# Ten of 32 weight chunks as three products of rounded halves, and the weights in a ring: a transformer block on one core

## The chip, the cores and the metric

One core of a Trainium2 chip runs the whole program. The metric is the device time of one execution in microseconds (us), the median over several runs; lower is better. PE is TensorE (matmuls), PEld its weight loads, DVE is VectorE, ACT is ScalarE, POOL is GpSimd, SP the engine that issues most DMAs.

## The reference

The input x has shape (8, 256, 128). The block is a post-norm transformer layer without learned norm weights:

```python
x = layernorm(x + attention(x))       # 16 heads of 8, window |i-j| <= 8, biases
W1 = compose(fc1_logits, fc1_A, fc1_B)   # 128 x 512
W2 = compose(fc2_logits, fc2_A, fc2_B)   # 512 x 128
x = layernorm(x + gelu(x @ W1) @ W2)
# compose: top_k with k = 32 of 32, w = softmax of the logits,
#          einsum('k,kir,kro->io', w, A, B), rank r = 64
```

Since all 32 primitives are selected, each composed weight is one matrix product over a contraction of 32 * 64 = 2048 rows, in which the rows of the narrow factor (128 columns) are weighted by the softmax and the wide factor has 512 columns.

## The kernel before

All arithmetic is on one core; five engines run their own lists of instructions, written out by hand, and meet through semaphores. There is no planner: the order in the lists is the order of the work.

**Composing the weights.** The 2 * 2048 contraction rows are cut into 32 chunks of 128 rows (`CH` = 16 for W1, then 16 for W2). A chunk is 128 x 640 f32, 320 KB: 128 narrow columns and 512 wide ones. `load_chunk` (SP, L225 to L229) brings it to its own place in `parts`; a chunk's load waits until the chunk two before it has landed, so that two are under way (`chunk_loaded`, one semaphore for even chunks and one for odd). Between the chunks SP also issues the loads of the images, transposed (`xT`, L219) and not (`xr`, L223). `scale_pair` (POOL, L715 to L721) weights the narrow columns of two chunks in one instruction, in place. `compose` (PE, L340 to L351) multiplies a chunk as one f32 matmul of 128 x 128 weights and 512 columns into one PSUM bank, `w_ps`. In the trace such a matmul shows as two MATMUL and two LDWEIGHTS instructions. After chunk 15 ACT copies W1 out, rounded to fp32r (L513, `w1h`), and DVE makes the remainder `w1l` (L656); chunk 16 overwrites the bank and waits for that. After chunk 31 ACT copies W2 out (L526).

**The loop over images.** PE's loop (L390 onward; b = 0 to 6) does, for each image: `scores(b + 1)` (L294, L299), `project_out(b - 1)` (L327), one chunk, the first half of `attend(b)` (L316), one chunk, `turn_x1(b - 2)` (L337), the second half of `attend(b)`, one chunk, `values(b + 1)` (L281), one chunk, `project(b + 3)` (L268, L269). Loops 1 to 6 thus compose chunks 8 to 31, four in each; chunks 0 to 7 are composed before loop 1. The places of the four chunks in a loop are called first to fourth here.

**ACT's loop** (L509 to L523; its round b runs beside PE's loop b) does: in round 3 first the copy of W1; `place_q(b + 2)` (four instructions, L468, after both halves of the scores); the exponentials of the first half (L488); `place_k(b + 2)` (L474), for which PE's `turn_x1(b - 2)` waits; `copy_x1T(b - 2)` (L492), which waits for `turn_x1(b - 2)`; the exponentials of the second half; `place_v(b + 1)` (four instructions, L481), for which the next `project_out` waits.

**DVE's loop** (L650 to L669) does: `normalise(b - 1)` (L589, L591, L598), in round 3 the remainder of W1, `shift` of each half of the scores (L575, L577), `add_residual(b - 1)` (L607, L611), two transposes of the probabilities `turn_p` (L583), `moments(b - 1)` (L616) and `split_x1T(b - 2)` (L621).

**POOL's loop** (L752 to L759) does: `bias_x(b + 1)` (L726), two `scale_pair` and `normalise_z(b - 1)` (L734 to L741). After the loops come the two feed-forward products for groups of 512 tokens: `ff_in` (L359, L360, L361) makes three fp32r products of rounded halves, each 128 x 128 weights and 512 columns, and `ff_out` (L366, L372) the second matrix.

Of the kernel before, what the change touches and what calls it, by code (L numbers as in the profile page):

```python
# [6 lines left out]
F32R = mybir.dt.float32r  # L7
# [19 lines left out]
NP, R = 32, 64  # L27
CH = NP * R // P
PAIR = 2
PAIRS = 2 * CH // PAIR  # L30
WARM = 6
KK = P // R
# [5 lines left out]


FIRST_CHUNKS = 3  # L40


C_BQKV, C_QM, C_LG, C_END = 0, 3, 7, 7 + 2 * NP
# [3 lines left out]
def block_kernel(nc, x, xt, w_qk_t, small, v_masks, late, weights, out):  # L47
# [4 lines left out]
    with ExitStack() as ctx:  # L52
# [47 lines left out]
        lsum = sb("lsum", [P, 2])  # L100
        linv = sb("linv", [P, 2])
        wcol = sb("wcol", [P, 2 * CH])
        parts = sb("parts", [P, 2 * CH, D + F])
        w1h = sb("w1h", [P, F], F32R)
        w1l = sb("w1l", [P, F], F32R)
        w2t = sb("w2t", [P, F])
# [38 lines left out]
        late_loaded = sem("late_loaded")  # L145
        xT_loaded = [sem(f"xT_loaded{b}") for b in range(B)]
        xr_loaded = [sem(f"xr_loaded{b}") for b in range(B)]
        chunk_loaded = [sem(f"chunk_loaded{n}") for n in range(PAIR)]
        stored = [sem(f"stored{n}") for n in range(2)]

        warm_made = sem("warm_made")
# [39 lines left out]
        x1T_copied = sem("x1T_copied")  # L191
        x1T_split = sem("x1T_split")

        composed = sem("composed")
        w1_copied = sem("w1_copied")
        w1_split = sem("w1_split")
        w2t_copied = sem("w2t_copied")
# [12 lines left out]

        block = ctx.enter_context(nc.Block())

        @block.sync
        def _(sp):
            sp.dma_start(wqkT[:, :, :], w_qk_t.rearrange("d (n m) -> d n m", n=2)).then_inc(wqk_loaded, 16)
            sp.dma_start(v_masks_sb[:, :], v_masks).then_inc(v_masks_loaded, 16)

            def load_xT(b):
                sp.dma_start(xT[:, b, HALO:HALO + S], xt[:, b, :]).then_inc(xT_loaded[b], 16)  # L219

            def load_xr(b):
                ts = slice(b * TILES, (b + 1) * TILES)
                sp.dma_start(xr[:, ts, :], x_v[:, ts, :]).then_inc(xr_loaded[b], 16)  # L223

            def load_chunk(c):  # L225

                if c >= PAIR:
                    sp.wait_ge(chunk_loaded[c % PAIR], 16 * (c // PAIR))
                sp.dma_start(parts[:, c, :], weights_v[:, c, :]).then_inc(chunk_loaded[c % PAIR], 16)  # L229

            load_xT(1)
            load_chunk(0)
            load_chunk(1)
# [12 lines left out]
            g = GROUPS - 1  # L246
            for tiles in LAST:
                a, e = tiles[0], tiles[-1] + 1
                sp.wait_ge(yo_made, GT * g + e)
                sp.dma_start(out_v[:, g * GT + a:g * GT + e, :], yo[:, g % 2, a:e, :]).then_inc(stored[g % 2], 16)  # L250
            sp.wait_ge(stored[0], 16 * GROUPS // 2)
            sp.wait_ge(stored[1], 16 * (GROUPS // 2 - 1 + len(LAST)))

        @block.tensor
        def _(pe):
# [83 lines left out]

            def compose(count):  # L340
                for c in range(done_chunks[0], done_chunks[0] + count):
                    if c % PAIR == 0:

                        pe.wait_ge(nar_scaled, c // PAIR + 1)
                    if c == CH:
                        pe.wait_ge(w1_split, 1)
                    mm = pe.matmul(w_ps, parts[:, c, 0:D], parts[:, c, D:], start=(c % CH == 0), stop=(c % CH == CH - 1),  # L347
                                   skip_group_check=True)
                    if c % CH == CH - 1:
                        mm.then_inc(composed, 1)  # L350
                done_chunks[0] += count  # L351

            def ff_in(g, i):
# [101 lines left out]
        def _(act):  # L455
# [29 lines left out]
            def exponentials(b, n):  # L485
                act.wait_ge(shifted, 2 * b + n + 1)
                p = pr[:, 2 * n:2 * n + 2, :, 0:KW].rearrange("p c m k -> p (c m) k")
                act.activation(p, p, ACT.Exp).then_inc(exp_done, 1)  # L488

            def copy_x1T(b):  # L490
                act.wait_ge(x1_turned, b + 1)
                act.activation(x1h[:, b * S:(b + 1) * S], xt_ps, ACT.Copy).then_inc(x1T_copied, 1)  # L492
# [16 lines left out]
            for b in range(-1, B - 1):  # L509

                if b == 3:
                    act.wait_ge(composed, 1)
                    act.activation(w1h[:, :], w_ps, ACT.Copy).then_inc(w1_copied, 1)  # L513
                if b + 2 < B:
                    place_q(b + 2)
# [2 lines left out]
                    place_k(b + 2)  # L518
                if b >= 2:
                    copy_x1T(b - 2)  # L520
                exponentials(b + 1, 1)
                if b >= 0:
                    place_v(b + 1)  # L523

            act.wait_ge(composed, 2)
            act.activation(w2t[:, :], w_ps, ACT.Copy).then_inc(w2t_copied, 1)  # L526
            gelu(0, 0)
            gelu(0, 1)
# [174 lines left out]
        def _(pool):  # L703
# [10 lines left out]

            def scale_pair(i):  # L715
                cs = slice(i * PAIR, (i + 1) * PAIR)
                for n in range(PAIR):
                    pool.wait_ge(chunk_loaded[n], 16 * (i + 1))
                pool.tensor_tensor(parts[:, cs, 0:D], parts[:, cs, 0:D],  # L719
                                   wcol[:, cs].unsqueeze(2).broadcast_to([P, PAIR, D]),  # L720
                                   ALU.mult).then_inc(nar_scaled, 1)  # L721

            def bias_x(b):
                pool.wait_ge(xr_loaded[b], 16)
# [27 lines left out]
            for b in range(B):  # L752
                if b + 1 < B:
                    bias_x(b + 1)
                for i in (2 * b + 4, 2 * b + 5):
                    if i < PAIRS:
                        scale_pair(i)
                if b >= 1:
                    normalise_z(b - 1)  # L759
            normalise_z(B - 1)  # L760
# [65 lines left out]
```

## Time and profile before

| what | value |
|---|---|
| runs of the kernel before | 123.64, 124.48, 125.18 us; median 124.48 |
| the profiled execution | 124.21 us, of which the span from the first to the last instruction is 122.4 |
| mean granted TensorE clock in it | 0.987 of full speed |
| busy: PE, DVE, ACT, POOL | 113.5, 86.3, 61.4, 40.4 us |

The profile is one execution. Its page has the busy time of each engine, the span in 40 slices, the chain of work that ended last, and the costliest groups of instructions. The chain tells which engine set the end at each moment; an engine can be busy most of the time and not be on it. A timeline row has start, duration, engine, line, operation, tiles, a count where several instructions are merged, and in brackets the engine's idle time just before and what ended it.

### The profile page before, as it was taken

The page shows a single profiled execution, that of the slowest core. Times are in us where ns is not written, and L with a number is a line of the kernel's source. Part 1 is how long each engine was busy: PE and PEld are TensorE (multiplying, and loading weights), DVE is VectorE, ACT ScalarE, POOL GpSimd, SP SyncE. Part 2 cuts the span into 40 slices and gives each one's busy share as a digit, 9 for nine tenths or more (in the row PEclk, how much of TensorE's full clock was granted, in tenths as well). Part 3 has the DMA queues.
Part 4 walks back from the last instruction along what each step waited for, and adds up shares of the span by engine and source line. Part 5 has one row for each costly group of instructions (what it writes and reads, how often), then busy time and mean ns, then how long its engine had stood idle before and what let it go on. Part 6 is the DMA issues. An engine that isn't in the chain of part 4 may idle for free.

```text
span 122.4 us, 5577 instructions
## 1 busy us (share of the span) xinstructions
PE 113.5 (93%) x2476; PEld 80.6 (66%) x2476; DVE 86.3 (71%) x203; ACT 61.4 (50%) x118; POOL 40.4 (33%) x74
## 2 busy tenths in 40 slices
PE   6799799999999999999999999999999999999920
PEld 2377285477658467647765845665699988898920
DVE  4242998954994998899499499689955174636691
ACT  3292927553672856855466294514785134524200
POOL 8310133304209348208404701700606611120250
PEclk9999999999999999999999999999999999999995
DMA  3877687687577678658661000000000001102033
GB/s 70 273 251 233 183 241 235 187 241 211 164 226 234 182 230 213 183 141 244 193 176 58 5 0 5 5 0 5 5 5 0 0 5 47 38 26 62 1 85 86
DMA packets 10679, 14.55 MB, mean 119 GB/s; under 512 B 1056, under 2 KB 6560, under 8 KB 10656
## 3 DMA queue, kind: packets, MB, share of 16 engines
q1 hardware_dynamic: 10224, 13.84, 38.8%
q8 instruction: 19, 0.31, 1.1%
q10 hardware_dynamic: 432, 0.36, 1.1%
q14 instruction: 4, 0.03, 0.1%
HBM read 13.15 MB, written 1.05 MB: 116 GB/s over the span
## 4 chain that ended last, share of the span: by engine, by line
PE 81%; DMA 9%; DVE 2%; SPq 2%; issue 2%; POOL 1%; POOLq 1%; ACT 1%; ACTq 0%
PE ps L347 25%; PE ps L316 10%; PE ps L299 10%; PE ps L366 9%; DMA parts<-in_weights 9%; PE ps L281 5%; PE ps L327 4%; PE ps L359 3%; PE ps L360 3%; PE ps L361 3%; PE ps L268 2%; PE ps L269 2%; PE ps L337 2%; PE ps L372 2%; PE ps L294 2%
## 5 line engine op out<-in xcount | busy, mean ns | idle before, releaser
L347 PE MATMUL ps<-parts 128*128 128x512 f32 x64 | 34.9, 632 | 0.9 <-POOL parts L719 0.9
L468 ACT ACTIVATE qx<-ps,bqm,small_sb 128x256 f32<-128x256 f32 x32 | 15.4, 563 | 17.9 <-PE ps L299 15.5
L575 DVE TENSOR_REDUCE top<-ps 128x16 f32<-128x768 f32 x16 | 15.2, 949 | 13.0 <-PE ps L299 13.0
L583 DVE STREAM_TRANSPOSE pT<-pr 128x1024 f32<-128x1024 f32 x16 | 19.6, 1230 | 0.0
L719 POOL TENSOR_TENSOR parts<-parts,wcol 128x256 f32<-128x256 f32 x16 | 9.8, 613 | 26.2 <-DMA parts<-in_weights 23.4
L488 ACT ACTIVATE pr<-pr 128x768 f32<-128x768 f32 x16 | 13.5, 844 | 9.1 <-DVE pr L577 9.1
L481 ACT ACTIVATE vx<-ps 32x288 f32<-32x288 f32 x32 | 13.6, 424 | 7.3 <-PE ps L281 6.7
L316 PEld LDWEIGHTS ps<-vx,pT 128*32 128x32 f32 x1024 | 11.9, 111 | 7.8 <-issue 7.7
L577 DVE TENSOR_TENSOR pr<-ps,top 128x768 f32<-128x768 f32 x16 | 15.3, 957 | 0.6
L299 PEld LDWEIGHTS ps<-kx,qx 32*128 32x128 f32 x512 | 15.5, 188 | 0.0
L299 PE MATMUL ps<-kx,qx 32*128 32x48 f32 x512 | 15.1, 266 | 0.0
L316 PE MATMUL ps<-vx,pT 128*32 128x36 f32 x1024 | 13.7, 202 | 0.0
L499 ACT ACTIVATE hT<-ps 128x512 f32<-128x512 f32 x16 | 9.2, 599 | 7.5 <-PE ps L361 6.8
L347 PEld LDWEIGHTS ps<-parts 128*128 128x128 f32 x64 | 9.7, 189 | 3.7 <-POOL parts L719 1.7
L366 PEld LDWEIGHTS ps<-w,hT 128*128 128x128 f32 x96 | 11.3, 192 | 1.0 <-ACT hT L499 0.7
L366 PE MATMUL ps<-w,hT 128*128 128x128 f32 x96 | 11.6, 276 | 0.3 <-ACT hT L499 0.3
L734 POOL TENSOR_TENSOR rstd<-mv,epsc 128x2 f32<-128x2 f32 x8 | 1.6, 196 | 29.1 <-DVE mv L616 29.1
L281 PEld LDWEIGHTS ps<-v_masks_sb,xT 128*32 128x32 f32 x576 | 6.2, 116 | 6.5 <-issue 6.5
L281 PE MATMUL ps<-v_masks_sb,xT 128*32 128x32 f32 x576 | 7.2, 204 | 0.5 <-issue 0.5
L492 ACT ACTIVATE x1h<-ps 128x256 fp32r<-128x256 f32 x8 | 3.1, 383 | 8.7 <-PE ps L337 8.7
L767 POOL TENSOR_TENSOR rstd<-veps,halfc 128x4 f32<-128x4 f32 x3 | 3.0, 1007 | 13.4 <-DVE veps L625 13.4
L359 PE MATMUL ps<-x1h,w1h 128*128 128x512 f32 x16 | 7.2, 452 | 0.0
(78 smaller groups left out, 147.9 us busy)
## 6 DMA issues: line engine op xcount, KB each, us to landing
parts<-in_weights SPq DMA_DIRECT2D x32, 320.0 KB, 3.7
xr<-in_x SPq DMA_DIRECT2D x8, 128.0 KB, 4.3
xT<-in_x_t SPq DMA_DIRECT2D x7, 128.0 KB, 3.9
out<-yo SPq DMA_DIRECT2D x3, 256.0 KB, 2.3
v_masks_sb<-in_v_masks SPq DMA_DIRECT2D x1, 200.0 KB, 4.0
late_sb<-in_late ACTq DMA_DIRECT2D x1, 192.0 KB, 5.3
xT<-in_x_t ACTq DMA_DIRECT2D x1, 128.0 KB, 3.8
wqkT<-in_w_qk_t SPq DMA_DIRECT2D x1, 128.0 KB, 3.6
```

What stands on the lines that cost most here:

```text
L281: mm = pe.matmul(v_ps[QB * u:QB * (u + 1), m * NQ * HD:(m + 1) * NQ * HD], xT[:, b, m * QB:(m + 1) * QB], wvT[:, u, :], start=True, stop=True)
L299: mm = pe.matmul(s_ps[:, j, m * KW:(m + 1) * KW], qx[r, m, :, :], kx[r, m * QB:m * QB + KW], start=False, stop=(m == BLOCKS - 1), skip_gro ...
L316: mm = pe.matmul(o, pT[:, b % 2, j, m, w, :], vx[:, b % 2, m + w, j, :, :], start=(w == 0), stop=(w == 1))
L347: mm = pe.matmul(w_ps, parts[:, c, 0:D], parts[:, c, D:], start=(c % CH == 0), stop=(c % CH == CH - 1), skip_group_check=True)
L359: pe.matmul(h_ps[i], w1h[:, f], x1h[:, tokens], start=True, stop=False)
L366: mm = pe.matmul(ff_ps[:, t * D:(t + 1) * D], hT[:, i, t * P:(t + 1) * P], w2[:, i, :], start=(i == 0 and t == 0), stop=(i == FI - 1), ski ...
L468: act.activation(qx[:, :, u, :], q_ps(b).rearrange("p (m q) -> p m q", q=QB), ACT.Identity, bias=bqm[:, u:u + 1], scale=qm[:, u:u + 1]).th ...
L481: act.activation(vx[r, b % 2, :, :, u, 0:HD], v_ps[r, :].rearrange("p (m j d) -> p m j d", m=NWIN, j=NQ), ACT.Copy).then_inc(v_placed, 1)
L488: act.activation(p, p, ACT.Exp).then_inc(exp_done, 1)
L575: dve.tensor_reduce(t3, s4, AX.X, ALU.max).then_inc(max_found, 1)
L577: dve.tensor_tensor(pr[:, 2 * n:2 * n + 2, :, 0:KW], s4, t3.unsqueeze(3).broadcast_to([P, 2, BLOCKS, KW]), ALU.subtract).then_inc(shifted, 1)
L583: dve.transpose(pT[:, b % 2, 2 * n:2 * n + 2, :, :, :].rearrange("p c m w q -> p (c m w q)"), pr[:, 2 * n:2 * n + 2, :, :].rearrange("p c ...
```

## The change

It touches composing and its loads alone.

1. `parts` becomes a ring of 16 chunks instead of 32 places; chunk c from 16 on waits until chunk c - 16 is composed. Three loads instead of two may be under way, with three semaphores.
2. Pairs 7, 9, 11, 13 and 15, that is chunks 14, 15, 18, 19, 22, 23, 26, 27, 30 and 31, are "split". Each of these ten is composed by three fp32r matmuls of 128 x 128 weights and 512 columns (high x high, high x low, low x high) in place of one f32 matmul. In PE's loops 2 to 6 they are the third and the fourth chunk.
3. ACT makes the high side of a split chunk in `round_chunk`: a copy of the wide 512 columns to fp32r, the weighted narrow 128 columns (Identity with a scale per partition), and their copy to fp32r. It does so one image ahead, in its rounds 1 to 5: the first chunk of the two before the second exponentials, the other one after them.
4. POOL makes the low side in `split_chunk`: the wide and the narrow remainder, two subtractions, in rounds 1 to 5, after its remaining `scale_pair` and ahead of `normalise_z`. Five `scale_pair` go. The halves have four buffers in turn.
5. Every composed chunk counts up `chunk_done`, which also replaces the semaphore `composed`.

```diff
+RING = 16
+UNDER_WAY = 3
+SPLIT_PAIRS = [i for i in range(7, PAIRS) if i % 2]
+HALVES = 4
...
-        parts = sb("parts", [P, 2 * CH, D + F])
+        parts = sb("parts", [P, RING, D + F])
...
+        def chunk_in(eng, c):
+            eng.wait_ge(chunk_loaded[c % UNDER_WAY], 16 * (c // UNDER_WAY + 1))
+
+        split = [c for i in SPLIT_PAIRS for c in range(i * PAIR, (i + 1) * PAIR)]
...
-                if c >= PAIR:
-                    sp.wait_ge(chunk_loaded[c % PAIR], 16 * (c // PAIR))
-                sp.dma_start(parts[:, c, :], weights_v[:, c, :]).then_inc(chunk_loaded[c % PAIR], 16)
+                if c >= UNDER_WAY:
+                    sp.wait_ge(chunk_loaded[c % UNDER_WAY], 16 * (c // UNDER_WAY))
+                if c >= RING:
+                    sp.wait_ge(chunk_done, c - RING + 1)
+                sp.dma_start(parts[:, c % RING, :], weights_v[:, c, :]).then_inc(chunk_loaded[c % UNDER_WAY], 16)
...
+                    if c in split:
+                        k = split.index(c)
+                        n = k % HALVES
+                        pe.wait_ge(wide_low, k + 1)
+                        pe.wait_ge(narrow_low, k + 1)
+                        pe.matmul(w_ps, narh[:, n, :], widh[:, n, :], start=start, stop=False, skip_group_check=True)
+                        pe.matmul(w_ps, narh[:, n, :], widl[:, n, :], start=False, stop=False, skip_group_check=True)
+                        mm = pe.matmul(w_ps, narl[:, n, :], widh[:, n, :], start=False, stop=stop,
+                                       skip_group_check=True)
...
+            def round_chunk(k):
+                c, n = split[k], k % HALVES
+                chunk_in(act, c)
+                act.wait_ge(wcol_made, 1)
+                if k >= HALVES:
+                    act.wait_ge(chunk_done, split[k - HALVES] + 1)
+                act.activation(widh[:, n, :], parts[:, c % RING, D:], ACT.Copy).then_inc(wide_high, 1)
+                act.activation(narw[:, n, :], parts[:, c % RING, 0:D], ACT.Identity,
+                               scale=wcol[:, c:c + 1]).then_inc(narrow_weighted, 1)
+                act.wait_ge(narrow_weighted, k + 1)
+                act.activation(narh[:, n, :], narw[:, n, :], ACT.Copy).then_inc(narrow_high, 1)
...
+                halves = [k for k, c in enumerate(split) if c // 4 == b + 2]
+                for k in halves[0:1]:
+                    round_chunk(k)
                 exponentials(b + 1, 1)
+                for k in halves[1:]:
+                    round_chunk(k)
...
+            def split_chunk(k):
+                c, n = split[k], k % HALVES
+                pool.wait_ge(wide_high, k + 1)
+                pool.tensor_tensor(widl[:, n, :], parts[:, c % RING, D:], widh[:, n, :],
+                                   ALU.subtract).then_inc(wide_low, 1)
+                pool.wait_ge(narrow_high, k + 1)
+                pool.tensor_tensor(narl[:, n, :], narw[:, n, :], narh[:, n, :],
+                                   ALU.subtract).then_inc(narrow_low, 1)
...
-                    if i < PAIRS:
+                    if i < PAIRS and i not in SPLIT_PAIRS:
                         scale_pair(i)
+                for k, c in enumerate(split):
+                    if c // 4 == b + 2:
+                        split_chunk(k)
```

## Rows read from the trace of the kernel before

**Rows 1.** The page: busy time by engine, and the chain that ended last.

```profile
PE 113.5 (93%) x2476; PEld 80.6 (66%) x2476; DVE 86.3 (71%) x203; ACT 61.4 (50%) x118; POOL 40.4 (33%) x74
...
PE 81%; DMA 9%; DVE 2%; SPq 2%; issue 2%; POOL 1%; POOLq 1%; ACT 1%; ACTq 0%
```

**Rows 2.** The chain in order of time, PE's loop 2: start, us, what.

```profile
37.16 0.27 PE ps L294 x4
...
39.80 0.86 PE ps L347 x2
...
43.68 1.05 PE ps L347 x2
...
47.41 0.27 PE ps L294 x4
```

**Rows 3.** The chain: three fp32r products of 512 columns behind one another.

```profile
97.33 0.24 PE ps L359
...
97.80 0.23 PE ps L361
```

**Rows 4.** Groups by line and form, PEld: count, busy us, mean ns of one.

```profile
L360 PEld LDWEIGHTS ps<-x1l,w1h 128*128 128x128 f32 x16 | 3.0, 190 | 0.6 <-issue 0.2
```

**Rows 5.** Timeline of the start, 7 to 17 us.

```profile
7.74 0.34 SPq L229 DMA_DIRECT2D parts<-in_weights  x1
...
11.88 1.98 PE L347 MATMUL ps<-parts 128*128 128x512 f32 x4
...
14.08 0.61 POOL L719 TENSOR_TENSOR parts<-parts,wcol 128x256 f32<-128x256 f32 x1 [4.65 <-DMA parts<-in_weights]
...
14.74 1.13 PE L347 MATMUL ps<-parts 128*128 128x512 f32 x2 [0.88 <-POOL parts L719]
...
14.91 0.96 DVE L577 TENSOR_TENSOR pr<-ps,top 128x768 f32<-128x768 f32 x1
...
16.89 0.34 PE L294 MATMUL ps<-band_bf,pick_bf 32*128 32x384 bf16 x4
```

**Rows 6.** Groups by line and form, ACT and POOL: count, busy us, mean ns of one.

```profile
L488 ACT ACTIVATE pr<-pr 128x768 f32<-128x768 f32 x16 | 13.5, 844 | 9.1 <-DVE pr L577 9.1
...
L726 POOL TENSOR_TENSOR xr<-xr,row_bias 128x256 f32<-128x256 f32 x8 | 5.8, 727 | 2.7 <-DVE row_bias L664 2.7
...
L474 ACT ACTIVATE kx<-ps,small_sb 128x256 f32<-128x256 f32 x7 | 3.2, 457 | 0.0
...
L513 ACT ACTIVATE w1h<-ps 128x512 fp32r<-128x512 f32 x1 | 0.6, 597 | 0.0
```

**Rows 7.** Timeline of ACT's round 2 and the start of round 3.

```profile
42.44 0.20 PEld L337 LDWEIGHTS ps<-late_sb,x 128*128 128x128 f32 x2 [0.76 <-ACT kx L474]
...
42.91 0.38 ACT L492 ACTIVATE x1h<-ps 128x256 fp32r<-128x256 f32 x1 [0.53 <-PE ps L337]
...
45.53 1.78 ACT L481 ACTIVATE vx<-ps 32x288 f32<-32x288 f32 x4 [0.81 <-PE ps L281]
...
47.96 0.69 DVE L656 TENSOR_TENSOR w1l<-ps,w1h 128x512 fp32r<-128x512 f32 x1 [0.19 <-ACT w1h L513]
...
49.33 0.71 PE L327 MATMUL ps<-late_sb,cT 128*128 128x128 f32 x4
49.45 0.96 DVE L575 TENSOR_REDUCE top<-ps 128x16 f32<-128x768 f32 x1 [0.79 <-PE ps L299]
```

**Rows 8.** Timeline of POOL, the wait for chunks 14 and 15, and normalise_z(1).

```profile
36.72 0.61 POOL L719 TENSOR_TENSOR parts<-parts,wcol 128x256 f32<-128x256 f32 x1 [3.09 <-DMA parts<-in_weights]
...
46.92 0.61 POOL L741 TENSOR_TENSOR x<-x,rstd 128x256 f32<-128x256 f32 x1
```

**Rows 9.** Timeline of PE's loop 6: DVE from the last scores to cT.

```profile
80.07 0.96 DVE L575 TENSOR_REDUCE top<-ps 128x16 f32<-128x768 f32 x1 [1.51 <-PE ps L299]
...
88.19 0.45 DVE L598 STREAM_TRANSPOSE cT<-cx 128x256 f32<-128x256 f32 x1
...
88.75 0.52 PEld L327 LDWEIGHTS ps<-late_sb,cT 128*128 128x128 f32 x4 [0.53 <-issue]
```

More of the change, by code:

```diff
@@ L102, in block_kernel @@
         wcol = sb("wcol", [P, 2 * CH])
-        parts = sb("parts", [P, 2 * CH, D + F])
+        parts = sb("parts", [P, RING, D + F])
+        narw = sb("narw", [P, HALVES, D])
+        narh = sb("narh", [P, HALVES, D], F32R)
+        narl = sb("narl", [P, HALVES, D], F32R)
+        widh = sb("widh", [P, HALVES, F], F32R)
+        widl = sb("widl", [P, HALVES, F], F32R)
         w1h = sb("w1h", [P, F], F32R)
@@ L147, in block_kernel @@
         xr_loaded = [sem(f"xr_loaded{b}") for b in range(B)]
-        chunk_loaded = [sem(f"chunk_loaded{n}") for n in range(PAIR)]
+        chunk_loaded = [sem(f"chunk_loaded{n}") for n in range(UNDER_WAY)]
         stored = [sem(f"stored{n}") for n in range(2)]
@@ L192, in block_kernel @@
         x1T_split = sem("x1T_split")
-        composed = sem("composed")
+        wide_high = sem("wide_high")
+        narrow_weighted = sem("narrow_weighted")
+        narrow_high = sem("narrow_high")
+        wide_low = sem("wide_low")
+        narrow_low = sem("narrow_low")
+        chunk_done = sem("chunk_done")
         w1_copied = sem("w1_copied")
@@ L341, in compose @@
                 for c in range(done_chunks[0], done_chunks[0] + count):
-                    if c % PAIR == 0:
-                        pe.wait_ge(nar_scaled, c // PAIR + 1)
+                    start, stop = c % CH == 0, c % CH == CH - 1
                     if c == CH:
                         pe.wait_ge(w1_split, 1)
[L347 to L350, printed above, removed]
+                    if c in split:
[7 more added lines that the diff above has]
+                                       skip_group_check=True)
+                    else:
+                        i = c // PAIR
+                        pe.wait_ge(nar_scaled, i + 1 - sum(p < i for p in SPLIT_PAIRS))
+                        mm = pe.matmul(w_ps, parts[:, c % RING, 0:D], parts[:, c % RING, D:], start=start, stop=stop,
+                                       skip_group_check=True)
+                    mm.then_inc(chunk_done, 1)
                 done_chunks[0] += count
@@ L511, in _ @@
                 if b == 3:
-                    act.wait_ge(composed, 1)
+                    act.wait_ge(chunk_done, CH)
                     act.activation(w1h[:, :], w_ps, ACT.Copy).then_inc(w1_copied, 1)
@@ L520, in _ @@
                     copy_x1T(b - 2)
+                halves = [k for k, c in enumerate(split) if c // 4 == b + 2]
+                for k in halves[0:1]:
+                    round_chunk(k)
                 exponentials(b + 1, 1)
+                for k in halves[1:]:
+                    round_chunk(k)
                 if b >= 0:
                     place_v(b + 1)
-            act.wait_ge(composed, 2)
+            act.wait_ge(chunk_done, 2 * CH)
             act.activation(w2t[:, :], w_ps, ACT.Copy).then_inc(w2t_copied, 1)
@@ L716, in scale_pair @@
                 cs = slice(i * PAIR, (i + 1) * PAIR)
-                for n in range(PAIR):
-                    pool.wait_ge(chunk_loaded[n], 16 * (i + 1))
-                pool.tensor_tensor(parts[:, cs, 0:D], parts[:, cs, 0:D],
+                for c in range(i * PAIR, (i + 1) * PAIR):
+                    chunk_in(pool, c)
+                r = slice(i * PAIR % RING, i * PAIR % RING + PAIR)
+                pool.tensor_tensor(parts[:, r, 0:D], parts[:, r, 0:D],
                                    wcol[:, cs].unsqueeze(2).broadcast_to([P, PAIR, D]),
                                    ALU.mult).then_inc(nar_scaled, 1)
+            def split_chunk(k):
[6 more added lines that the diff above has]
+                                   ALU.subtract).then_inc(narrow_low, 1)
             def bias_x(b):
```

## The prediction, made before the changed kernel was run

> **What bounds the kernel now.** I read the page's busy line and its chain first: PE is busy 113.5 of 122.4 us and is 81% of the chain that ended last, the loads 9% [rows 1]. So the end is set by PE nearly throughout, and by the first loads; an edit counts if it shortens PE's list, or if it makes PE wait. The chain in order of time then gives PE's loops. Loop 2 lasts from 37.16 to 47.41, 10.25 us, with no step between that is not PE [rows 2]. The change must therefore be priced in three places: the start, PE's third and fourth chunks of loops 2 to 6, and the room that ACT and DVE have within a loop of 10.25 us.
>
> **PE: the ten chunks.** An f32 chunk costs 1.05 us as third and fourth of a loop, but 0.86 behind `project_out` [rows 2]. The 0.2 between them is the load of full 128-column weights behind the matmuls on 32-column tiles, which can't be hidden; it belongs to the place, not to the product. 0.86 is four passes of 0.214. An fp32r product of the same shape, behind another, costs 0.235: from 97.33 to 97.80 are two [rows 3]. Three are 0.70, and in these places the same 0.2 comes on top: 0.90 against 1.05, a saving of 0.15 for each chunk. It is not 0.35, which the bare products would say. Bounds: 0 (the 0.2 grows with three loads) and 0.35 (it vanishes). Ten chunks: 1.5 us.
>
> A rule of the Trainium skill speaks against this step. Its row first: the load of an fp32r product lasts 190 ns [rows 4], yet the products follow each other every 235 [rows 3], so the load lies beside the product before. "TensorE: Matmul & The Clock Gate", section "Part 3: Packing small matmuls — row/col tiling", says that a weight load overlaps with matmuls in flight only when their row groups differ; here they are the same, and each product would pay its load as well. By that a split chunk would cost more than the f32 one; the trace contradicts it, and the sum goes by the trace. What it would give is a rival below.
>
> Not all ten savings reach the end. In loop 6, the last, DVE works without a pause from the last scores (80.07) to cT (88.19 + 0.45 = 88.64), and PE's `project_out` starts at 88.75 behind that [rows 9]. There DVE is as late as PE, so the two chunks of loop 6 save nothing: 8 x 0.15 = 1.2 us. In the other loops the same DVE work (8.6 us) has a loop of 9.9 around it, a little over 1 us of room.
>
> **The start.** Scores of image 0 end at 11.88, then PE composes chunks 0 and 1 and stands still for 0.88 until 14.74, because POOL weights chunks 2 and 3 only at 14.08, having waited 4.65 for their loads [rows 5]. Chunk 2 was issued at 7.74, when chunk 0 had landed [rows 5]. With three under way, chunk 2 goes out at once behind the loads ahead of it on SP, and chunk 3 at about 7.7 in its stead. The same bytes stand ahead of chunk 3, but the queue no longer pauses; I estimate its landing at 12.3 to 13.2, hence the weighted pair at 12.9 to 13.8, before PE wants it at 13.86. Then PE goes on until the next scores, which wait for DVE's shift, done at 14.91 + 0.96 = 15.87 [rows 5]; PE began them at 16.89 [rows 5] and would be there at 16.0. So nearly the whole 0.88 is won. Bounds: 0 (three loads share what two had) and 0.9.
>
> **ACT: rounding.** From SBUF no Copy to fp32r stands in the trace. The nearest rows: 512 columns with Copy 0.597, 256 with a pointer for the bias 0.457, 768 from SBUF 0.844; 256 with Copy 0.38 [rows 6, 7]. Along 0.38 and 0.597 (0.84 ns for a column), 128 columns are 0.28; a pointer adds 0.07. So wide 0.60, narrow 0.35, its copy 0.28: 1.23, and I take 1.25 with the wait between the last two, less an overlap. Lower bound 0.95, all overlapped; upper 1.8, if each costs as the next wider row (0.844, 0.457, 0.38) and the wait 0.1. Ten: 12.5 us on an engine busy for 61.4, in its rounds 1 to 5.
>
> Where it lies decides. In round 2 `copy_x1T` ends at 43.29, `place_v` starts at 45.53 and ends at 47.31 [rows 7]. New, leaving the gain of the start aside: rounding 43.29 to 44.54, exponentials to 45.38, rounding to 46.63, `place_v` to 48.40. PE's next `project_out` needs `place_v`; it stood at 49.33 and comes at 49.03 when the two chunks are shorter: 0.6 of room. The scores end after that, so `place_q` isn't late. Behind the rounding on ACT wait the second exponentials; DVE's second `turn_p` and `normalise` end some 0.1 later, inside DVE's room. In ordinary rounds the cover holds.
>
> In round 3 it does not. There the copy of W1 comes first: 48.40 to 49.0, then DVE's remainder, 0.69 [rows 7], to 49.7, before the shift, which stood at 49.45 [rows 7] and would be at 49.15. DVE starts 0.55 late, the exponentials and `place_k` with it, and `turn_x1` waits for `place_k` with almost no room: in loop 2 its weights load at 42.44, released by L474 [rows 7]. Chunk 16 also waits for the remainder, 0.2. Together I take a stall of 0.45 us, once; bounds 0 and 1.5 (rounding at 1.8).
>
> **POOL.** A wide remainder has two full inputs: twice the 256 columns of L726 at 0.727 [rows 6], at most 1.45, and about 1.25 if a fixed part is in it; the narrow one 0.4. Two chunks: 3.3 us per round, against one `scale_pair` of 0.61 that goes. POOL now waits for ACT, and `normalise_z` is queued behind. In round 2 it ended at 46.92 + 0.61 = 47.53 [rows 8]; new, the second wide remainder starts at 46.0, `normalise_z` at 47.7, its end is at 50.0. `turn_x1` of the next loop needs it some 5 us into the loop, at 52.4. Cost nothing; if that cover went, it would be the excess over those 2.4.
>
> **Ring and loads.** Chunk 31 waits until chunk 15 is composed, before 47.41 [rows 2], and is wanted after 80 [rows 9]: a wait in the ring costs nothing, and behind it on SP stand only loads wanted later still. But ACT now needs chunks 14 and 15 an image earlier than PE did: one round of 10.25 ahead of 43.29 and 45.38, that is at 33.0 and 35.1, and 0.9 less with the gain of the start; both had landed only at 36.72 [rows 8]. The third load under way has to bring chunk 15 forward by 2.5 us, in some 20 us of a queue that no longer pauses; I expect it. If not, ACT's round 1 runs up to 2 us late, and 0.3 to 0.6 us of that reach PE.
>
> **The sum.** Against the profiled execution: 124.21 - 1.2 - 0.88 + 0.45 = 122.6. The median of the runs is 0.27 higher, so the same sum from there is 122.8; I forecast 122.6. About 2% (2.5 us) is what a measurement of this kernel can tell from no change.
>
> **The rivals.**
> - *All of it arrives.* The rounding is short enough (under 1.05 us) that round 3 stalls nothing, and part of the 0.2 behind the tiles goes: 8 x 0.2 + 0.9 = 2.5, time 121.7. For it speaks that two of the three instructions wait for nothing before them on ACT and may overlap; against it, that the narrow copy waits for its predecessor, and that DVE's chain of rows 9 holds loop 6.
> - *The start gives nothing.* Loads are limited by bandwidth, chunk 3 lands at 13.9 as before, chunk 15 late: 124.2 - 1.2 + 0.45 = 123.4, and up to 123.9 with the delay in round 1. Against: the queue waits for landings now.
> - *ACT becomes the bound, slower than before.* At 1.8 us a rounding, `place_v` ends 1.1 later than in my sum, 0.5 beyond the 0.6 of room: 0.5 behind each of rounds 3, 4 and 5, and 1.1 more at the head of round 3. 122.6 + 1.5 + 1.1 = 125.2. It decides above about 1.7 us, where the stalls equal the 2.1 won. For it: no row has these instructions from SBUF; against: a line through the rows gives 1.25.
> - *Loads aren't hidden*, the mechanism behind the page's rule: three times 0.214 + 0.19, and 0.2, are 1.41 a chunk, 0.36 more than f32; ten are 3.6, less the start: 126.9. Rows 3 and 4 speak against it.
>
> **How the numbers follow.** Forecast 0.42; all arrives 0.24; start gives nothing 0.17; ACT bound 0.12; loads not hidden 0.02; something unseen and slower 0.03. The range leaves out the last three and the far end of the second: 121.1 to 124.8. Faster by over 2% is under 122.0: the second case and a little of the first, 0.27. Slower by over 2% is above 127: 0.04. The rest, 0.69, is within 2%.
>
> **What would show it.** Right: the products of a split chunk follow at 0.235, the chain's PE steps from the chunk's begin to the next tile operation are 0.90; no idle PE at 14; PE's loops 4 and 5 last 9.95; loop 3 longer, with PE idle before `turn_x1` or chunk 16; behind loop 6 PE idle 0.3 to 0.4 before `project_out`. Wrong: rounding far from 1.25, PE waiting for `place_v` in every loop, POOL's `normalise_z` releasing PE, or ACT waiting for chunk 14.

## The result and the profile after

| | before | after |
|---|---|---|
| median of the runs of one series, us | 124.23 (123.39 to 126.25, 11 runs) | 122.98 (121.19 to 123.67, 11 runs) |
| ratio | | 0.9865, 95% interval 0.9821 to 0.9909 |
| profiled execution, its span | 124.21, 122.4 | 121.19, 119.4 |

The change makes the kernel 1.35% faster; 122.6 was forecast. Here and below a ratio leaves out the runs that took over 1.5% more than the fastest of their kernel, in one experiment nine of twelve, so it can stand up to 0.014 below the quotient of two medians. The page after the change, busy time and chain:

```profile
PE 111.0 (93%) x2486; PEld 81.8 (69%) x2486; DVE 86.2 (72%) x203; ACT 71.8 (60%) x148; POOL 54.2 (45%) x89
...
PE 82%; DVE 8%; DMA 3%; issue 3%; POOLq 1%; ACT 1%; POOL 0%; ACTq 0%
```

Against [rows 1], PE still sets the end. ACT gained 10.4 us and POOL 13.8, and their shares of the chain did not rise. DMA fell from 9% of it to 3%: that is the start. DVE rose from 2 to 8%: the chain now runs through it in loop 6. "Issue", time in which the engine on the chain waits for nothing that the profile shows, rose from 2 to 3%. Only a part of that is PE's, four pauses of together 1.0 us where before had one of 0.48, and these pauses are what the study turned on.

Where the time went is best seen by PE's stages. Each number is the time from one start of the scores to the next (the last but one to `project_out`), read from the chain and the timeline of PE:

| stage | before | after | difference |
|---|---|---|---|
| span's start to scores of image 0 | 9.79 | 8.04 | -1.75 |
| to scores of image 1 (the start) | 7.09 | 6.03 | -1.06 |
| loop 0 | 10.29 | 10.29 | 0 |
| loop 1 (no split chunk) | 9.92 | 10.22 | +0.30 |
| loops 2 and 3 | 10.25, 10.27 | 10.26, 10.28 | 0 |
| loops 4 and 5 | 10.27, 10.09 | 9.96, 9.82 | -0.31, -0.27 |
| loop 6, to `project_out` | 10.82 | 10.82 | 0 |
| the rest | 33.64 | 33.62 | 0 |

The first line is not the change's. PE's list up to the scores of image 0 is the same in both kernels, but the full clock, the upper of its two levels, was granted at 10.04 in the one execution and at 6.33 in the other. The second product of `project`, the same in every image, took 0.85 us at 5.38 and 0.43 at 7.68, behind the grant at 6.33. The number of loads does not decide it: with two under way it was granted at 6.95 in another profile below, with three at 10.06 and 10.52 in two others. Of the 3.1 us between the two spans, 1.75 belong to that, and the runs indeed show a median gap of only 1.25.

Of the other lines, some are as forecast. The chain in loop 4 shows a third chunk between the attend and the next operation on tiles:

```profile
60.94 0.80 PE ps L339 x51
61.73 0.43 PE ps L373
62.17 0.23 PE ps L374
62.40 0.23 PE ps L375
62.63 0.76 PE ps L304 x55
```

0.43 + 0.23 + 0.23 is 0.89, where [rows 2] had 1.05; the 0.2 behind the tiles is in the 0.43. At the start the timeline has no idle time left, six matmuls in one piece where [rows 5] had 0.88 between four and two:

```profile
10.03 2.94 PE L381 MATMUL ps<-parts 128*128 128x512 f32 x6
...
11.18 0.61 POOL L771 TENSOR_TENSOR parts<-parts,wcol 128x256 f32<-128x256 f32 x1 [2.23 <-DMA parts<-in_weights]
```

Loops 1 to 3 are not as forecast, and the round in which a stall was expected is not either. Loops 2 and 3 show it between 41 and 50 us. The chain there:

```profile
41.17 0.43 PE ps L373
41.60 0.23 PE ps L374
41.83 0.24 PE ps L375
42.07 0.49 PE ps L304 x38
42.56 0.15 issue
42.71 0.46 PE ps L304 x29
...
48.41 0.28 PE ps L339 x12
48.69 0.15 issue
48.84 0.75 PE ps L339 x42
49.58 1.05 PE ps L381 x2
```

The values of loop 2 take from 42.07 to 42.71 + 0.46 = 43.17, 1.10; in loop 4 they took 0.76 (62.63 to 63.39). The attend of loop 3 takes 1.17 instead of 0.80. A third pause of 0.18 stands ahead of the projection of loop 1, at 33.45. Each costs 0.3 to 0.4 with what is slow beside it, as much as a loop's two split chunks win (2 x 0.16). One such pause, 0.48 at 76.28, stood in the chain of before.

The experiments ask, in this order: what the loads alone give and whether they bring the pauses; how much room the rounding has; what the pauses are; and what the split is worth once they are out of the way. Each gives two numbers: the ratio to the kernel before, on the same chip, and what the profile's stages show.

### The profile page after: what moved, and what is told of

It reads as the page before. It is cut to its first block, busy times and chain, and to the rows that moved or that the text cites. A ratio compares the mean times of both kernels' runs of the same rounds, so it can differ in the third digit from the quotient of the medians.

```text
span 119.4 us, 5673 instructions
## 1 busy us (share of the span) xinstructions
PE 111.0 (93%) x2486; PEld 81.8 (69%) x2486; DVE 86.2 (72%) x203; ACT 71.8 (60%) x148; POOL 54.2 (45%) x89
## 3 DMA queue, kind: packets, MB, share of 16 engines
HBM read 13.15 MB, written 1.05 MB: 119 GB/s over the span
## 4 chain that ended last, share of the span: by engine, by line
PE 82%; DVE 8%; DMA 3%; issue 3%; POOLq 1%; ACT 1%; POOL 0%; ACTq 0%
PE ps L381 16%; PE ps L322 12%; PE ps L339 9%; PE ps L399 9%; PE ps L304 5%; PE ps L291 4%; PE ps L350 4%; PE ps L292 3%; PE ps L373 3%; DMA xT<-in_x_t 3%; PE ps L392 3%; PE ps L394 3%; PE ps L393 3%; DVE pT L634 2%; PE ps L317 2%
## 5 line engine op out<-in xcount | busy, mean ns | idle before, releaser
L381 PE MATMUL ps<-parts 128*128 128x512 f32 x44 | 23.4, 626 | 0.0
L778 POOL TENSOR_TENSOR widl<-parts,widh 128x512 fp32r<-128x512 f32 x10 | 12.9, 1287 | 16.5 <-ACT widh L529 16.5
L771 POOL TENSOR_TENSOR parts<-parts,wcol 128x256 f32<-128x256 f32 x11 | 6.7, 615 | 12.3 <-DMA parts<-in_weights 9.5
L381 PEld LDWEIGHTS ps<-parts 128*128 128x128 f32 x44 | 6.7, 189 | 2.2 <-issue 1.0
L787 POOL TENSOR_TENSOR xr<-xr,row_bias 128x256 f32<-128x256 f32 x8 | 5.8, 728 | 3.6 <-DVE row_bias L715 3.6
```

The costliest lines, as they stand in the source:

```text
L381: mm = pe.matmul(w_ps, parts[:, c % RING, 0:D], parts[:, c % RING, D:], start=start, stop=stop, skip_group_check=True)
L778: pool.tensor_tensor(widl[:, n, :], parts[:, c % RING, D:], widh[:, n, :], ALU.subtract).then_inc(wide_low, 1)
```

## The experiments

**The loads alone.** The kernel before, with three loads under way and nothing else of the change:

```diff
+UNDER_WAY = 3
...
-                if c >= PAIR:
-                    sp.wait_ge(chunk_loaded[c % PAIR], 16 * (c // PAIR))
...
+                if c >= UNDER_WAY:
+                    sp.wait_ge(chunk_loaded[c % UNDER_WAY], 16 * (c // UNDER_WAY))
...
```

> The kernel before with three chunk loads under way, no ring and no split. Theory A (the third load takes away the stall of the start, and it is the heavier load traffic that delays the fetch of PE's instructions): PE's idle 0.88 us before chunk 2 is gone, the time is 0.6 to 1.0 us under before (ratio 0.992 to 0.995), and PE shows pauses of 0.15 to 0.35 us that wait for nothing shown, inside the matmuls on small tiles, before the last chunk has landed at about 55 us. Rival B (the pauses come from PE's longer list with the three products): the same gain at the start, and no such pause before 55 us.

Ratio 0.9885 (0.9805 to 0.9964). PE has no idle time before chunk 2, and from the scores of image 0 to those of image 1 are 6.04 us (8.30 to 14.34) where before had 7.09. So the start is worth the 0.88 forecast and a little more, by the loads alone. Loops 1 to 4 last 10.34, 10.25, 10.27, 10.27; two pauses, 0.14 at 33.88 and 0.44 at 74.17, none in loops 2 and 3. The third load by itself does not bring those. The longer loop 1 does come without the split: 10.34 here, 10.22 in the changed kernel, 9.92 before.

**The split with two loads under way.** The changed kernel, its third load taken back:

```diff
-                if c >= UNDER_WAY:
-                    sp.wait_ge(chunk_loaded[c % UNDER_WAY], 16 * (c // UNDER_WAY))
+                if c >= PAIR:
+                    e = c - PAIR
+                    sp.wait_ge(chunk_loaded[e % UNDER_WAY], 16 * (e // UNDER_WAY + 1))
```

> The changed kernel with two loads under way throughout, ring, rounding and three products kept. Theory A: PE's idle of 0.9 us at chunk 2 is back, no pauses during the loads, so loops 3 and 4 last 9.95 us instead of 10.27; ACT's round 1 waits for chunks 14 and 15, and a stall of 0.3 to 0.6 us reaches PE at the head of loop 2. Time 0.3 to 1.0 us under before (ratio 0.992 to 0.998). Rival B: pauses of 0.3 us in loops 2 and 3 as in the changed kernel; time equal to before or above.

Ratio 0.9976 (0.9917 to 1.0035): the gain is gone. The timeline of this run, ACT and PE (125.84 us, while the twelve runs went from 122.47 to 126.43, so the sizes are those of a long one):

```profile
14.26 1.13 PE L382 MATMUL ps<-parts 128*128 128x512 f32 x2 [2.06 <-POOL parts L772]
...
35.04 0.63 ACT L530 ACTIVATE widh<-parts 128x512 fp32r<-128x512 f32 x1 [3.05 <-DMA parts<-in_weights]
...
39.94 0.68 PE L351 MATMUL ps<-late_sb,cT 128*128 128x128 f32 x4 [1.31 <-ACT vx L515]
```

ACT stands 3.05 for chunk 14 and drags `place_v` behind it, for which PE's `project_out` waits 1.31. The prediction priced this loss of cover at 0.3 to 0.6; here it is over twice that. The third load is thus no extra: the split, which reads its chunks an image earlier, needs it. Pauses remain (45.74, 56.65, 77.52), so they don't come from the third load.

**The rounding made longer.** The wide copy is made twice:

```diff
+        wide_again = sb("wide_again", [P, F], F32R)
...
+                act.activation(wide_again[:, :], parts[:, c % RING, D:], ACT.Copy)
```

> The changed kernel with the wide copy to fp32r made twice on ACT (once into a buffer that nobody reads), so a rounding costs 1.75 us instead of 1.17. Theory (ACT has room in the ordinary rounds and little at the head of round 3): W1's remainder ends about 1.1 us later, loop 3 is 0.6 to 1.1 us longer, the other loops 0 to 0.3 each, together 0.8 to 2.0 us over the changed kernel (ratio to before 0.993 to 1.003). Rival (ACT is nowhere near the bound): within 0.3 us of the changed kernel, ratio 0.984 to 0.990.

Ratio 0.9967 (0.9917 to 1.0017), about 1% above the changed kernel's. The extra copy measured 620 ns, which makes a rounding 1.75 us, just above the 1.7 at which the prediction let ACT become the bound. The ratio fits that by its number, but ACT did not become the bound: loop 4 lasts 9.94, as in the changed kernel (9.96). Round 3, with the copy of W1, is the tight place, and its timeline shows how tight:

```profile
48.84 0.60 ACT L560 ACTIVATE w1h<-ps 128x512 fp32r<-128x512 f32 x1
49.40 0.71 PE L351 MATMUL ps<-late_sb,cT 128*128 128x128 f32 x4
49.47 0.69 DVE L709 TENSOR_TENSOR w1l<-ps,w1h 128x512 fp32r<-128x512 f32 x1 [1.53 <-ACT w1h L560]
...
50.08 0.95 DVE L628 TENSOR_REDUCE top<-ps 128x16 f32<-128x768 f32 x1
```

DVE's shift begins 0.7 behind `project_out`. PE stands 0.10 ahead of chunk 16 and 0.16 ahead of `turn_x1`, and loop 3 lasts 10.49, 0.55 more than loop 4. The rest of this execution's loss stands in its start (1.87 idle before chunk 2, long before the first rounding), in loop 1 (10.93, with a pause of 0.89) and in pauses of 0.43 and 0.68. No run shows how much of it the copy causes.

**Two loads again from chunk 16 on.** It parts the start from the traffic behind it:

```diff
-                    sp.wait_ge(chunk_loaded[c % UNDER_WAY], 16 * (c // UNDER_WAY))
+                    e = c - (PAIR if c >= 16 else UNDER_WAY)
+                    sp.wait_ge(chunk_loaded[e % UNDER_WAY], 16 * (e // UNDER_WAY + 1))
```

> The changed kernel with three loads under way up to chunk 15 and two from chunk 16 on. Theory A: the gain of the start stays (no idle before chunk 2), chunks 14 and 15 land in time, and the pauses after 35 us in loops 2 and 3 are gone, so these loops last 9.95 us; 0.5 to 0.7 us under the changed kernel (ratio to before 0.979 to 0.984). Rival B: pauses as in the changed kernel, ratio 0.986.

Ratio 0.9816 (0.9762 to 0.9871). The start stays without idle time; pauses of 0.71 at 44.07 and 0.73 at 74.96 stay as well. The one of loop 3 did not come (9.94). A third load is thus not needed for a pause, nor is any load: the one near 75 us comes when the last chunk has long landed (58.8 here). Loads can still lengthen one, as the packets below show.

**What the pauses have in common.** Counting PE's recorded instructions from the first (matmuls, weight loads and some 80 for semaphores), the pauses of all runs, those below included, stand at a few counts: 705, 961, 1473, 1985, 2241, 2497 and 3777, each give or take one. All are 193 and a multiple of 256. (Idle times of 0.1 to 0.16 ahead of `turn_x1` in loop 3, at other counts, are no such pauses: there PE waits for `place_k`.) The page has a queue for instructions with 19 packets:

```profile
q8 instruction: 19, 0.31, 1.1%
```

0.31 MB in 19 packets are 16 KB each, and PE has 2 x 2486 + 80 = 5052 recorded instructions, 19 times 256 and a rest. So I read a packet as PE's next 256 instructions, and a pause as PE at the end of one block with the next not yet there. The number of packets bears that out: it is 19 in every profile whose list has 5022 to 5056 instructions and 20 in those with 5058 to 5088, and the twentieth place, 193 + 19 x 256 = 5057, lies just inside a list of 5058. The times of single packets, from the records of that queue:

```
run      packet lands at   PE goes on at   between
before   75.28             76.76           1.48
after    41.39             42.71           1.32
after    47.37             48.84           1.47
after    72.44             73.77           1.33
e2       45.27             46.69           1.42
e4       43.42             44.78           1.36
e8       33.42             34.77           1.35
```

In all 34 pauses of 0.1 us or more in the fourteen profiles PE goes on 1.2 to 1.6 after the packet lands, and at none of the other 222 such places behind the first does it pass sooner than 1.2. Ahead of a pause the packet sets out 0.6 to 3.1 after PE has entered the block before, and takes 0.9 to 2.0 (over all packets up to 2.25 while chunks are loading, 1.47 at most afterwards), so a block that PE runs through quickly meets the end first. The second attend (128 instructions in 0.80), a chunk (4 in 1.05) and the values (144 in 0.76) are 276 instructions in 2.6 us, while the scores take 128 in 1.7; the split makes the same stretch 0.16 shorter. Three theories can be told apart: the place in PE's list (a count), the loads (already against), or a place in the work.

**The list moved by 36.** The warm-up in 24 matmuls of 128 columns instead of 6 of 512, the same columns in all:

```diff
-WARM = 6
+WARM = 24
+WARM_COLS = 128
...
-                pe.matmul(ps[:, 0, :], warm_in[:, 0:P], warm_in[:, :], start=True, stop=True)
+                pe.matmul(ps[:, 0, 0:WARM_COLS], warm_in[:, 0:P], warm_in[:, 0:WARM_COLS], start=True, stop=True)
```

> The changed kernel with the same 3072 warm-up columns cut into 24 matmuls of 128 instead of 6 of 512, so that PE's list holds 36 recorded instructions more ahead of the work. Theory C (PE's instructions come in blocks of 256, one 16384-byte packet each, and PE stands still at a block's boundary when it has used the block up faster than the next one was fetched): the boundaries move by 36, the pauses at recorded instructions 1985, 2241 and 3778 of the changed kernel are gone from those places, none over 0.3 us in loops 2 to 5, the sum of the pauses falls by 0.5 to 1.2 us; loop 5 lasts 9.4 us. Ratio to before 0.976 to 0.982. Rival D (a pause belongs to the place in the work: the matmuls on small tiles behind the split chunks): pauses in values of loops 2 and 5 as before, ratio 0.986.

Ratio 0.9869 (0.9787 to 0.9950). The pauses keep their counts (1474, 1985, 2498, 3778) and so move against the work. PE's timeline in loop 5, first of the changed kernel, where the pause comes behind 60 of the 72 values:

```profile
72.52 0.73 PE L304 MATMUL ps<-v_masks_sb,xT 128*32 128x32 f32 x60
73.77 0.32 PE L304 MATMUL ps<-v_masks_sb,xT 128*32 128x32 f32 x12 [0.52 <-issue]
```

and of this run, where it comes behind 42:

```profile
74.62 0.58 PE L305 MATMUL ps<-v_masks_sb,xT 128*32 128x32 f32 x42
76.32 0.45 PE L305 MATMUL ps<-v_masks_sb,xT 128*32 128x32 f32 x30 [1.12 <-issue]
```

18 matmuls and their 18 loads earlier: 36 instructions. The place is shown: it goes by the count, not by the work. The sizes that I expected were missed: the pauses sum to 2.25 us, more than the changed kernel's 1.0, where a fall of 0.5 to 1.2 was expected.

**The list moved by 20** (16 warm-up matmuls of 192 columns, edited as above):

> The same with 16 matmuls of 192 columns: 20 instructions more. Theory C: no pause in values of loop 5, but new long ones where two halves of attend now fall into one block: 1.0 to 1.6 us near the end of loop 1 and 0.9 to 1.3 us in loop 3; sum of the pauses 0.3 to 1.2 us over the changed kernel, ratio to before 0.988 to 0.998. Rival D: as the changed kernel, 0.986.

Ratio 0.9996 (0.9952 to 1.0040). The pause at the end of loop 1 is there, 1.13 long:

```profile
33.02 0.76 PE L305 MATMUL ps<-v_masks_sb,xT 128*32 128x32 f32 x65
34.91 0.27 PE L305 MATMUL ps<-v_masks_sb,xT 128*32 128x32 f32 x7 [1.13 <-issue]
```

and loop 1 lasts 11.33. The one in loop 3 did not come, and loop 5, for which none was expected, has 0.60 at 75.42. So a boundary's count says where a pause can be, not that it is there or how long.

**A longer warm-up.** The next two are about the first stage: 24 warm-up matmuls of 176 columns, in the changed kernel and in the one before.

> The changed kernel with 24 warm-up matmuls of 176 columns: the list moved by 36 as in the first of these runs, and the warm-up about 0.9 us longer, so that PE does not stand still before the first projection. Theory (the idle time there decides when the full clock is granted: idle 0.16 us went with 4.8 us, 0.25 with 6.3 to 7.1, 0.7 with 10.0): the full clock comes before 6.5 us in the profile, the scores of image 0 start at 7.5 to 8.2 us, and slow starts no longer occur among the runs; 0.5 to 1.2 us under the first of these runs in the median, ratio to before 0.966 to 0.976. Rival (the clock at the start is chance that the warm-up doesn't reach, or the later start of the projection eats it): within 0.3 us of the first of these runs.

> The kernel before with the same 24 warm-up matmuls of 176 columns. Theory: the full clock before 6.5 us, but PE then waits for chunks 2 and 3, which land no earlier: its idle time there grows from 0.88 to 2 us or more, so little of the earlier clock arrives: ratio to before 0.985 to 0.998. Rival: the whole gain of the clock arrives without the third load, ratio 0.980 to 0.986.

Ratios 0.9855 (0.9765 to 0.9944) and 0.9964 (0.9918 to 1.0011). The full clock is granted at 4.77 and 5.47, and the scores of image 0 stand at 7.89 in both, as expected. But PE then arrives before the loads: 0.59 and 1.94 idle before chunk 2. The first ratio is that of the shorter warm-up (0.9869), so the gain of 0.5 to 1.2 us did not come. This is the timeline of the second of the two, where [rows 5] had 0.88:

```profile
13.80 1.12 PE L348 MATMUL ps<-parts 128*128 128x512 f32 x2 [1.94 <-POOL parts L720]
```

In this one the scores of image 0 come 1.90 earlier than before and those of image 1 only 0.94 (15.95): half of the earlier clock is given back at the next load, and loop 1, with a pause of 0.64, takes most of the rest.

**The dense stretch drawn apart.** In the changed kernel, PE composes the fourth chunk before the values, so the two blocks of small instructions no longer stand one chunk apart, and the long products come together:

```diff
                 attend(b, 1)
-                compose(1)
+                compose(2)
                 values(b + 1)
-                compose(1)
```

> The changed kernel with the fourth chunk of each loop composed ahead of values instead of behind it. The densest 256 recorded instructions of PE's list, the second half of attend and most of values, then have two chunks between them instead of one and take about 3.3 us instead of 2.5. Theory (PE waits where a block of 256 instructions is used up in less time than its successor takes, 3 to 4.5 us from one boundary to the end of the next fetch): fewer and shorter pauses in values, their sum in loops 1 to 5 under 0.7 us, loops 2 to 5 at 9.9 to 10.1; 0.3 to 1.0 us under the changed kernel, ratio to before 0.978 to 0.984. Rival (the fetch is so irregular that the order hardly matters): pauses of 0.3 us and more remain in two or more loops, ratio 0.985 to 0.990.

Ratio 0.9803 (0.9742 to 0.9865), 121.98 us. Its chain in loop 2:

```profile
42.50 0.43 PE ps L373
42.93 0.23 PE ps L374
43.16 0.24 PE ps L375
43.40 0.23 PE ps L373
43.63 0.23 PE ps L374
43.86 0.23 PE ps L375
44.09 0.76 PE ps L304 x54
44.85 0.63 PE ps L291 x2
```

The values take 0.76, and loops 1 to 4 last 9.95, 9.93, 10.07, 9.94. The order itself saves nothing in an ordinary loop: the second chunk loses its 0.2 behind the tiles, and the projection, now behind the values, has it instead (0.63 where 0.43 stood). In loop 5, where no projection follows, this profile has it won. At the counts two pauses are left, 0.11 at 34.86 (1473) and 0.56 at 74.67 (3777, in loop 5). Beside the ratio of the changed kernel (0.9821 to 0.9909) the gain is 0.6%, and the intervals overlap by a little; the stages are what shows it.

**Two steps further.** With that order, SP issues chunk 2 straight behind chunk 1 and each later `xr` one chunk later; then also two more warm-up matmuls (`WARM = 8`):

```diff
+            load_chunk(2)
...
-            for c in range(2, 2 * CH):
+            for c in range(3, 2 * CH):
-                if c % 4 == 2 and c // 4 + 1 < B:
+                if c % 4 == 3 and c // 4 + 1 < B:
```

> The previous kernel, and SP issues chunk 2 right behind chunk 1 and chunk 3 ahead of xr of image 1 (each xr one chunk later). Theory: chunk 3 lands about 0.5 us sooner, so PE's idle time before chunk 2 (0 to 1.9 us in the profiles so far) falls by up to 0.5 us; ratio 0.002 to 0.004 under the previous one. Rival: the queue's bandwidth is full, no difference.

> The previous kernel with 8 warm-up matmuls of 512 columns instead of 6. Theory: no idle time at 4 us, the full clock at 4.7 to 5.5 us as in the two runs with a longer warm-up, scores of image 0 at 7.7 to 8.2 us, and with chunk 3 earlier a part of that arrives: 0.2 to 0.8 us under the previous one in the median. Rival: PE only waits longer for chunk 2, within 0.2 us of the previous one.

Ratios 0.9733 (0.9659 to 0.9807) and 0.9794 (0.9739 to 0.9849); medians 122.25 and 121.56. In the first, PE has no idle time before chunk 2, but pauses of 0.60, 0.89 and 0.25; in the second the clock is up at 5.85 and 1.70 stand idle before chunk 2. Loops 2 to 4 have no pause in either and last 9.93 to 10.14, so what the order gives there is seen three times. Three intervals overlap, and the medians (121.98, 122.25, 121.56) order the three otherwise than the ratios: which is best stays open.

**The order without the split.** The kernel before, with three loads and the order of the run above:

> The kernel before with three loads under way and the fourth chunk ahead of values, but no split: all 32 chunks as f32. Theory (with the pauses out of the way a split chunk saves 0.15 to 0.17 us, so the ten are worth 1.2 us in loops 2 to 5): loops 2 to 4 last 10.20 to 10.35 us where the version with split chunks in this order has 9.93 to 10.07; 0.8 to 1.4 us slower than that version, ratio to before 0.986 to 0.993. Rival (order and loads give the whole gain, the split nothing that arrives): ratio 0.978 to 0.983, loops at 9.9 to 10.1.

Ratio 0.9895 (0.9840 to 0.9950). There is hardly a pause (0.34 at 35.41), and loops 2 to 4 last 10.25, 10.27, 10.27. The chain of its loop 2, two f32 chunks in a row, 1.91 where the split pair has 1.59 (42.50 to 44.09):

```profile
43.29 1.91 PE ps L348 x4
45.21 0.76 PE ps L282 x54
45.97 0.63 PE ps L269 x2
```

So with the same order and without pauses the split is worth 0.32, 0.20 and 0.33 in loops 2 to 4 (10.25, 10.27, 10.27 against 9.93, 10.07, 9.94), close to the 0.15 forecast for each chunk; the two ratios differ by 0.009, 1.1 us, though their intervals overlap.

## Why the prediction came out right, and where its steps did not

The time, its sign and its size came out as forecast: 122.98 against 122.6, inside the range. Step by step:

- **A chunk for 0.90, a saving of 0.15.** Right: 0.89, and the 0.2 behind the tiles stayed. The loads of the three products lie beside the products, which follow every 0.23 while one load lasts 0.19, as [rows 3, 4] had it.
- **The start, 0.88.** Right: the stage fell by 1.06, and the loads alone give it. The landing was mis-sized on the safe side: POOL had chunks 2 and 3 weighted at 11.8, where the sum had 12.9 to 13.8. Nor is it steady: that weighting starts at 11.0 to 13.0 in the eleven profiles with three loads and at 13.1 to 14.1 in the three with two, and a PE that comes early still waits (1.87 with the rounding made longer).
- **Loop 6 saves nothing.** Right. PE's `project_out` waits for DVE's cT behind the last loop; the list of waits after the change has it, with its total, count and longest:

```profile
PE ps L350 <- DVE cT L649: 0.5, 1, 0.5
```

- **POOL hidden, chunks 14 and 15 in time.** Right. A wide remainder took 1.29 us and a narrow one 0.46. `normalise_z` ends at 47.27, before the loop that uses it. Chunk 15 landed at 29.43 and ACT wanted it at 31.9. With two loads, where that cover goes, PE waited 1.31, not 0.3 to 0.6.
- **Round 3 stalls PE by 0.45.** Mis-sized: nothing here, and 0.11 where no pause hides it. The timeline of that round after the change:

```profile
40.69 0.62 ACT L529 ACTIVATE widh<-parts 128x512 fp32r<-128x512 f32 x1
...
41.85 0.83 ACT L521 ACTIVATE pr<-pr 128x768 f32<-128x768 f32 x1
...
45.52 0.60 ACT L558 ACTIVATE w1h<-ps 128x512 fp32r<-128x512 f32 x1
46.15 0.69 DVE L707 TENSOR_TENSOR w1l<-ps,w1h 128x512 fp32r<-128x512 f32 x1 [0.89 <-ACT w1h L558]
...
46.84 0.71 PE L350 MATMUL ps<-late_sb,cT 128*128 128x128 f32 x4
46.96 0.96 DVE L626 TENSOR_REDUCE top<-ps 128x16 f32<-128x768 f32 x1
```

  A rounding took 1.16 (40.69 to 41.85), not 1.25, so W1's copy came 0.2 earlier; and PE came to `project_out` 0.3 later than my sum, held by the pause in loop 2. The remainder ends at 46.84, as the scores do, and the shift follows. With the dense stretch drawn apart no pause stands in loop 2, and there `turn_x1` waits for `place_k` as the prediction had it. Its timeline:

```profile
50.14 1.12 PE L381 MATMUL ps<-parts 128*128 128x512 f32 x2
...
50.81 0.46 ACT L506 ACTIVATE kx<-ps,small_sb 128x256 f32<-128x256 f32 x1
...
51.37 0.41 PE L360 MATMUL ps<-late_sb,x 128*128 128x128 f32 x2
```

  PE stands from 51.26 to 51.37, and loop 3 lasts 10.07 between neighbours of 9.93 and 9.94. With the rounding at 1.75, loop 3 was 0.55 longer than loop 4. So the mechanism of this step was right; its size, and the bound of 1.7 built on it, were not.
- **Eight savings of 0.15 arrive, 1.2.** Wrong in this execution: 0.6 arrived (loops 4 and 5). In loops 2 and 3 the saving came and a pause, with what is slow beside it, took it, and loop 1 lost 0.30 with nothing to win. The step that failed is that a shorter PE list makes the loop shorter. It does so only while PE's instructions come in fast enough, and the trace of before had shown one place where they did not: the 0.48 of "issue" at 76.28 in its chain, for which I gave no reason.

The two errors are of opposite sign: 0.45 that was not paid, and 1.0 of pauses (0.30 + 0.34 + 0.37) that were, with the 0.30 of loop 1 coming without the split as well. Loops 1 to 5 gave 0.26 where the sum had 1.2 - 0.45 = 0.75; the start gave 1.06 for 0.88. In all 1.3 for 1.6. That the sum fits so well is in part luck.

Of the rivals, "all of it arrives" asked for a rounding under 1.05 and for part of the 0.2 behind the tiles to go; the rounding took 1.16 and the 0.2 stayed. "The start gives nothing" fell with the loads alone. "ACT becomes the bound" needs more than 1.75 us a rounding in ordinary rounds. "Loads aren't hidden" fell with the 0.23 of each product. One rule of the Trainium skill's page "TensorE: Matmul & The Clock Gate", section "Part 3: Packing small matmuls — row/col tiling", lets a weight load overlap only where the row groups differ; here they are the same, and the load of 0.19 is hidden all the same.

Shown by the runs: that the pauses stand at counted places in PE's list and move against the work when the list grows ahead of it; and that another order of the same work removes those of loops 2 and 3. These two loops have no pause in any of the four profiles without the split, one or two in six of the seven with the split in the old order, and none in the three with it in the new order; each kernel has one profile. Read from the records, which agree on the number of packets and on the time from landing to going on: that the packet is PE's next block. No run changed the packets themselves. Open: why a packet sets out 0.6 behind the boundary in one case and 3.1 in another, and so how long a pause becomes; and why the clock was granted at 6.33 in one execution and at 10.04 in the other (in the executions without a longer warm-up, an early grant went with a short idle time before the first projection, 0.26 and 0.76 in these two, and the order is not strict).

## What to carry to other kernels

When an engine is busy for nine tenths of the span, look for the time in which it waits for nothing that the profile shows, count its instructions to that place, and see whether the places have a common distance: here 256. Small instructions in dense rows can use up a block faster than the next one comes, and then a shorter operation between two such rows wins nothing until the rows are drawn apart. And price a switch between tile shapes by its place in the list, since it stays when the operation beside it gets cheaper, and moves when the order changes.

## What the runs showed of the hardware beyond what was expected

- PE can pause where a count of its recorded instructions reaches 193 and a multiple of 256, here for 0.1 to 1.2 us, and goes on 1.2 to 1.6 us after a 16 KB packet of the instruction queue has landed.
- ACT from SBUF: copies to fp32r 618 ns for 512 columns and 311 for 128, Identity to f32 with a scale from SBUF 390 for 128; POOL's remainders with two full inputs, 1287 ns for 512 columns and 460 for 128. The groups of the changed kernel:

```profile
L529 ACT ACTIVATE widh<-parts 128x512 fp32r<-128x512 f32 x10 | 6.2, 618 | 0.0
L530 ACT ACTIVATE narw<-parts,wcol 128x128 f32<-128x128 f32 x10 | 3.9, 390 | 0.0
L533 ACT ACTIVATE narh<-narw 128x128 fp32r<-128x128 f32 x10 | 3.1, 311 | 0.3
L778 POOL TENSOR_TENSOR widl<-parts,widh 128x512 fp32r<-128x512 f32 x10 | 12.9, 1287 | 16.5 <-ACT widh L529 16.5
L781 POOL TENSOR_TENSOR narl<-narw,narh 128x128 fp32r<-128x128 f32 x10 | 4.6, 460 | 0.0
```
